# Routed expert tiles of 128 slots in place of 256, with one bank of PSUM for the up products and six tiles in flight

**Profile.** One profiled execution on the slowest core, in us unless ns is written; L12 is line 12 of the kernel. 1 busy time (PEld: TensorE's weight loads), 2 busy tenths in 40 slices (PEclk: granted clock), 3 DMA queues, 4 the chain that ended last, 5 costly groups with the idle time before them and its releaser, 6 DMA issues.

```text
span 954.8 us, 15329 instructions
## 1 busy us (share of the span) xinstructions
PE 830.9 (87%) x3941; PEld 554.7 (58%) x3941; DVE 682.2 (71%) x1797; ACT 591.0 (62%) x1139; POOL 340.4 (36%) x329
## 2 busy tenths in 40 slices
...
GB/s 315 205 198 174 178 140 172 137 100 151 147 258 160 165 197 185 201 132 129 181 214 124 207 215 159 125 265 108 182 161 185 229 172 123 79 122 100 101 73 38
DMA packets 133589, 155.34 MB, mean 163 GB/s; under 512 B 13569, under 2 KB 89089, under 8 KB 133505
## 3 DMA queue, kind: packets, MB, share of 16 engines
...
## 4 chain that ended last, share of the span: by engine, by line
PE 43%; DVE 8%; ACT 7%; issue 7%; DMA 5%; POOL 5%; SPq 1%; POOLq 0%; DVEq 0%; ACTq 0%
PE bank L823 6%; PE bank L797 6%; PE bank L780 5%; PE bank L785 4%; POOL yg L1536 4%; PE bank L947 4%; PE bank L913 3%; DMA ys<-y_tile 2%; PE bank L854 2%; PE bank L901 2%; ACT relu L1130 2%; PE bank L887 2%; PE bank L924 2%; DMA gates<-gate_scratch 2%; PE bank L849 1%
## 5 line engine op out<-in xcount | busy, mean ns | idle before, releaser
L1536 POOL DMA_INDIRECT yg<-ys,index x128 | 129.5, 1011 | 147.3 <-DMA ys<-y_tile 110.5
L1522 POOL DMA_INDIRECT xs<-xn,index x128 | 130.7, 1021 | 107.4 <-DVE expert_of L1318 70.5
L1362 DVE TENSOR_TENSOR hid_m<-hid_m,bank 128x512 f32<-128x512 f32 x99 | 66.7, 684 | 76.8 <-PE bank L785 61.0
L1130 ACT ACTIVATE relu<-bank 128x512 bf16<-128x512 f32 x192 | 106.2, 606 | 17.6 <-PE bank L924 8.0
L797 PEld LDWEIGHTS bank<-w_tile,hid_m 128*128 128x128 f32 x792 | 99.4, 194 | 23.0 <-issue 14.6
L797 PE MATMUL bank<-w_tile,hid_m 128*128 128x128 f32 x792 | 106.7, 282 | 6.2 <-DVE hid_m L1362 3.8
L780 PE MATMUL bank<-xg,w_tile 128*128 128x256 f32 x396 | 104.0, 385 | 7.9 <-issue 5.1
L1474 DVE TENSOR_TENSOR hid<-relu 128x512 bf16<-128x512 bf16 x192 | 79.2, 424 | 43.0 <-ACT relu L1130 38.2
L785 PE MATMUL bank<-xg,w_tile 128*128 128x256 f32 x396 | 101.6, 379 | 0.0
L1551 POOL TENSOR_TENSOR rstd<-var,minus_half 128x4 f32<-128x4 f32 x32 | 35.5, 1110 | 181.0 <-DVE var L1189 180.8
L1048 ACT ACTIVATE hid_m<-bank 128x512 f32<-128x512 f32 x99 | 59.0, 598 | 62.1 <-PE bank L780 61.8
...
## 6 DMA issues: line engine op xcount, KB each, us to landing
...
gates<-gate_scratch SPq DMA_DIRECT2D x128, 256.0 KB, 4.3
...
```

Source lines behind the costliest of these rows:

```text
L1130: activation(relu16[:, k % 2], Z.bank(name, b)[:], ACT.Relu).then_inc(relu16_done, 1)
L1362: TT(hid_m[:, j % HID_RING], hid_m[:, j % HID_RING], Z.bank("m_up", j, 1)[:], ALU.mult).then_inc(mul_m_done, 1)
L1522: nc.gpsimd.indirect_dma_start(out=xs_dram[g % 2], out_offset=bass.IndirectOffsetOnAxis(ap=at, axis=0), in_=xn0[:, b % XN, n, :], in_offse ...
L1536: nc.gpsimd.indirect_dma_start(out=yg[:, b % 2, c, n, :], out_offset=None, in_=ys_dram[g % 2][0:rows], in_offset=bass.IndirectOffsetOnAxis ...
```

**Old kernel.**

| | before |
|---|---|
| median of the runs | 956.65 us |
| the profiled execution's own time | 956.62 us |
| span of its trace | 954.8 us |
| PE busy | 830.9 us (87%) |
| DVE busy | 682.2 us (71%) |
| ACT busy | 591.0 us (62%) |
| POOL busy | 340.4 us (36%) |
| DMA moved | 155.34 MB, mean 163 GB/s |
| chain that ended last, PE's share | 43% |

**Reference program.**

```python
scores = softmax(xt @ Wr)                       # 8 experts, H = 128, D = 256
topk_w, topk_idx = top_k(scores, 2)
topk_w = topk_w / (topk_w.sum(-1, keepdims=True) + 1e-20)
g = silu(einsum('th,ehd->etd', xt, Wg))
u = einsum('th,ehd->etd', xt, Wu)
out_all = einsum('etd,edh->eth', g * u, Wd)     # only the two chosen experts of a token count
out = sum(out_all[topk_idx, tok, :] * topk_w[..., None], 1)
out = out + (silu(x @ Sg) * (x @ Su)) @ Sd      # shared expert
```

**Patch.** A tile has 128 slots. The number of tiles is 23 + 39 + 39 + 39 + 23 = 163 in place of 15 + 23 + 23 + 23 + 15 = 99, so 20,864 slots are worked on in place of 25,344. The four up products of a tile (128 columns each) lie in one bank; one wait and one signal replace two, and the bank is free when VectorE's product has read it. Six tiles' weights, slots, hidden values and results are kept in place of four, and four transposed inputs in place of three. The orders of all five queues are new; a few lines of TensorE's are shown.

```diff
-SLOTS = 256
+SLOTS = 128
-XN, W_RING, HID_RING, XG_RING = 11, 4, 4, 3
+XN, W_RING, HID_RING, XG_RING = 11, 6, 6, 4
 ORDER = {
     "pe": """
...
-        r_up.34 s_down.2 a_xt.6 a_logits.7 s_up0.15 m_xt.3 m_xt.0 m_xt.4 r_up.26 m_up.71 m_up.30 m_down.4 m_down.5
-        m_up.26 m_xt.7 m_xt.3 m_up.10 m_down.4 m_up.52 m_xt.7 a_xt.3 s_up1.64 m_down.1 m_down.5 m_up.70 m_xt.3
...
+        s_up1.34 a_xt.2 s_down.6 a_logits.7 s_up0.10 r_up.35 m_xt.4 m_xt.2 m_up.6 m_up.7 m_xt.1 m_xt.4 m_xt.2
+        s_up1.03 m_down.5 m_down.1 m_up.4 m_up.6 m_up.2 m_down.7 m_xt.0 m_xt.5 m_xt.1 a_xt.4 m_up.3 m_up.7 m_up.0
...
-        hid_m = sb("hid_m", [P, HID_RING, T])
+        hid_m = sb("hid_m", [P, HID_RING, 2 * SLOTS])
...
-                ("m_up", silu_m_done, 1, (1,)), ("a_xt", x0t_done, 1, (1,)), ("a_logits", logit_done, 1, (1,)),
+                ("m_up", mul_m_done, 1, (1,)), ("a_xt", x0t_done, 1, (1,)), ("a_logits", logit_done, 1, (1,)),
...
-        Z.emptied_by["m_up", 1] = mul_m_done, 1, 1
...
             def m_up(j):
-                r = j % W_RING
-                g, u = Z.bank("m_up", j), Z.bank("m_up", j, 1)
+                r, z = j % W_RING, Z.bank("m_up", j)
                 pe.wait_ge(*Z.emptied("m_up", j))
                 pe.wait_ge(xg_done, upto(xg_done, j, 1))
                 pe.wait_ge(w_tile_in[r], 16 * (j // W_RING + 1))
-                for h in range(2):
-                    last = matmul(g[:, h * SLOTS:(h + 1) * SLOTS], w_tile[:, r, h * P:(h + 1) * P], xg[:, j % XG_RING],
+                for c in range(4):
+                    last = matmul(z[:, c * SLOTS:(c + 1) * SLOTS], w_tile[:, r, c * P:(c + 1) * P], xg[:, j % XG_RING],
                                   start=True, stop=True)
-                last.then_inc(Z.full, 1)
-                pe.wait_ge(*Z.emptied("m_up", j, 1))
-                for h in range(2):
-                    last = matmul(u[:, h * SLOTS:(h + 1) * SLOTS], w_tile[:, r, HID0 + h * P:HID0 + (h + 1) * P],
-                                  xg[:, j % XG_RING], start=True, stop=True)
                 last.then_inc(Z.full, 1)
...
             def m_xt(j):
-                act.wait_ge(Z.full, Z.filled("m_up", j - XG_RING, 1) if j >= XG_RING else 0)
+                act.wait_ge(Z.full, Z.filled("m_up", j - XG_RING) if j >= XG_RING else 0)
...
             def m_silu(j):
-                activation(hid_m[:, j % HID_RING], Z.bank("m_up", j)[:], ACT.Silu).then_inc(silu_m_done, 1)
+                activation(hid_m[:, j % HID_RING], Z.bank("m_up", j)[:, 0:2 * SLOTS], ACT.Silu).then_inc(silu_m_done, 1)
...
             def m_mul(j):
-                dve.wait_ge(Z.full, Z.filled("m_up", j, 1))
-                TT(hid_m[:, j % HID_RING], hid_m[:, j % HID_RING], Z.bank("m_up", j, 1)[:], ALU.mult).then_inc(mul_m_done, 1)
+                u = Z.bank("m_up", j)[:, 2 * SLOTS:4 * SLOTS]
+                TT(hid_m[:, j % HID_RING], hid_m[:, j % HID_RING], u, ALU.mult).then_inc(mul_m_done, 1)
```

More of the change, by code:

```diff
@@ new lines @@
+        a_logits.1 m_up.7 m_up.4 r_up.26 m_down.3 m_down.5 s_up0.01 s_up1.74 g_count.2 a_xt.6 s_down.3 a_logits.5
+        s_up0.07 s_up1.14 r_up.62 t_st.3 a_xt.5 a_logits.0 s_up1.17 s_down.6 b_xt.2 r_up.35 b_v.04 b_q.6 b_qs.2 b_k.3
+        b_ks.5 b_su0.6 b_su1.0 b_gt.4 t_st.2 s_up0.63 b_sd.0 b_s1.5 b_s02.2 b_s3.4 a_xt.6 a_logits.1 b_u0.6 b_u1.5
+        b_ur0.2 b_u2.4 b_u3.6 b_ur1.5 b_pt0.1 b_pt1.2 b_pt2.1 b_d0 b_pv.4 b_d1 c_u4.2 c_u5.1 c_ur2.6 c_u6.5 b_xt.4
+        c_u7.2 c_ur3.1 b_q.4 b_v.63 b_qs.5 b_k.4 b_ks.2 b_su0.5 b_su1.1 c_d2 b_s1.4 b_s02.2 b_gt.6 b_s3.3 b_sd.5
@@ new lines @@
+        m_xt.1 m_xt.6 m_up.1 c_d3 m_up.6 m_xt.4 m_xt.2 m_up.3 m_xt.4 b_pt0.0 b_pt1.1 b_pt2.0 b_u0.1 b_u1.0 b_ur0.1
+        b_u2.0 b_u3.2 b_ur1.4 b_pv.1 b_d0 b_d1 c_out.0 m_down.2 m_down.4 m_down.6 m_up.1 m_up.3 m_down.2 m_xt.0
+        c_u4.4 m_up.6 m_down.7 c_u5.1 c_ur2.2 c_u6.0 c_u7.4 c_ur3.3 m_xt.7 m_xt.1 m_up.2 m_down.7 c_d2 m_up.1 m_xt.6
+        m_xt.0 m_xt.7 s_down.4 c_d3 m_down.3 m_down.6 m_up.0 m_up.7 c_out.2 m_up.1 m_xt.4 m_xt.5 r_up.36 m_up.4
+        m_up.5 s_up0.36 g_count.3 m_down.2 m_down.0 m_down.7 m_down.1 m_down.2 m_xt.4 m_xt.0 m_xt.5 m_up.7 m_xt.1
@@ new lines @@
+        m_xt.2 s_up1.40 m_down.5 m_up.1 m_up.2 m_up.7 m_up.6 m_down.5 m_down.1 m_down.4 m_down.2 a_xt.7 m_xt.5 m_xt.6
+        m_xt.1 a_logits.0 m_up.4 m_up.2 m_up.7 m_xt.5 m_xt.6 s_down.1 m_down.3 m_down.0 m_down.5 m_up.6 m_up.4
+        m_down.2 m_down.7 m_xt.1 m_xt.3 m_xt.0 m_up.5 m_xt.6 m_xt.4 r_up.27 m_down.1 m_up.3 m_up.0 m_up.6 m_up.4
+        m_xt.5 s_up0.27 m_down.1 m_down.5 m_down.3 m_down.0 a_xt.6 m_up.4 a_logits.1 m_xt.5 m_xt.3 m_xt.0 m_xt.6
+        m_up.1 m_up.5 s_up1.30 m_down.6 m_down.4 m_down.1 m_up.2 m_up.5 m_down.3 m_xt.7 m_down.6 m_up.0 m_xt.4
@@ new lines @@
+        s_down.1 m_down.2 m_up.3 m_xt.5 m_xt.7 m_xt.6 m_xt.4 m_up.0 m_down.1 m_up.2 m_down.5 m_up.7 m_down.6 m_up.3
+        m_down.4 r_up.10 m_down.5 s_up0.26 s_up1.74 m_xt.3 m_xt.1 m_up.0 m_up.5 a_xt.2 m_down.7 m_xt.3 m_xt.1 m_xt.0
+        m_xt.6 s_down.4 a_logits.2 m_up.7 m_down.3 m_up.1 m_up.0 m_up.6 m_xt.2 s_up0.54 m_down.3 m_down.7 m_down.2
+        m_down.1 m_up.5 t_st.0 m_xt.6 m_xt.3 m_xt.7 m_down.2 m_up.1 m_xt.4 m_xt.5 r_up.63 m_up.7 m_down.0 m_up.2
+        m_down.4 m_up.5 m_up.6 m_xt.1 s_up1.30 a_xt.7 b_xt.4 m_down.1 b_v.25 b_q.6 b_qs.4 b_k.7 b_ks.1 b_su0.3
@@ new lines @@
+        b_su1.2 b_gt.5 a_logits.3 m_down.6 b_sd.4 m_down.2 m_up.7 b_s1.1 b_s02.5 b_s3.3 m_xt.6 m_xt.2 s_down.0 m_up.6
+        m_up.2 b_u0.0 b_u1.1 b_ur0.5 b_u2.3 b_u3.0 b_ur1.1 b_pt0.5 b_pt1.3 b_pt2.0 b_d0 b_d1 b_pv.5 m_down.7 m_down.1
+        m_down.3 m_xt.0 c_u4.6 m_up.2 c_u5.5 c_ur2.7 c_u6.1 c_u7.3 c_ur3.0 t_st.6 m_xt.5 m_up.5 m_down.2 m_xt.2
+        m_xt.7 m_xt.6 m_up.1 m_up.2 m_up.7 m_xt.6 c_d2 g_count.3 c_d3 m_up.0 b_xt.6 c_out.4 b_v.56 b_q.4 b_qs.1 b_k.5
+        b_ks.6 b_gt.4 b_su0.1 b_su1.4 m_down.5 m_down.6 b_s1.1 b_s02.2 b_s3.7 b_sd.0 m_down.4 m_down.5 m_down.6
@@ new lines @@
+        m_xt.4 m_xt.5 m_up.6 b_u0.4 m_up.5 b_u1.1 b_ur0.2 b_u2.7 b_u3.4 b_ur1.1 b_pt0.2 b_pt1.7 b_pt2.4 b_d0 b_d1
+        b_pv.2 m_down.6 m_down.1 m_xt.7 r_up.45 m_up.2 m_xt.6 s_up0.17 m_up.3 s_up1.45 a_xt.6 m_down.1 m_down.4
+        c_u4.2 c_u5.3 c_ur2.7 a_logits.6 s_down.1 c_u6.4 c_u7.5 c_ur3.2 m_xt.6 t_st.3 m_xt.7 c_d2 m_xt.1 m_xt.4
+        m_up.5 m_up.6 c_d3 m_up.7 m_up.1 m_xt.4 r_up.23 c_out.0 m_down.4 m_up.5 m_down.2 m_down.3 m_down.4 m_xt.0
+        m_xt.6 m_xt.7 m_up.1 b_xt.2 m_down.3 b_v.40 b_q.6 b_qs.7 b_k.5 b_ks.2 b_su0.3 b_gt.4 b_su1.0 a_xt.6 m_up.3
@@ new lines @@
+        b_sd.7 b_s1.5 b_s02.4 b_s3.2 a_logits.0 m_down.1 m_down.6 m_up.3 m_xt.0 m_xt.1 m_xt.6 b_u0.0 m_up.1 b_u1.6
+        b_ur0.5 b_u2.3 b_u3.4 b_ur1.2 m_down.0 m_up.6 m_up.0 b_pt0.5 b_pt1.3 b_d0 b_pt2.4 m_down.5 b_pv.1 b_d1
+        m_down.3 s_up0.42 s_up1.56 c_u4.1 c_u5.3 c_ur2.0 c_u6.4 c_u7.2 c_ur3.5 m_down.1 t_st.3 m_xt.1 m_up.1 s_down.6
+        c_d2 m_xt.0 m_xt.4 m_xt.2 m_xt.6 m_up.5 m_up.0 m_up.3 m_up.4 c_d3 m_down.2 m_down.6 m_xt.1 m_xt.5 r_up.72
+        b_xt.6 c_out.1 m_down.5 m_down.0 b_v.34 b_q.7 b_qs.2 b_k.6 b_ks.5 b_gt.0 b_su0.1 b_su1.3 m_down.4 m_up.7
@@ new lines @@
+        b_sd.2 b_s1.0 b_s02.6 b_s3.1 m_down.5 m_up.3 m_xt.4 s_up0.75 m_up.4 b_u0.7 b_u1.3 b_ur0.0 b_u2.6 b_u3.5
+        b_ur1.1 m_down.7 m_xt.3 s_up1.73 b_pt0.4 b_pt1.0 b_pt2.6 m_down.4 b_pv.0 b_d0 b_d1 m_up.6 s_down.4 m_down.5
+        c_u4.1 c_u5.7 c_ur2.0 c_u6.3 c_u7.6 c_ur3.4 t_st.5 m_xt.1 c_d2 m_xt.7 m_xt.0 m_xt.3 m_up.6 c_d3 m_up.4 m_up.1
+        m_up.7 m_xt.0 r_up.35 c_out.2 m_down.0 b_xt.6 m_down.4 b_v.35 b_q.2 b_qs.1 b_k.6 b_ks.7 b_su0.0 b_su1.4
+        b_gt.3 m_down.5 m_down.0 b_sd.2 m_up.4 b_s1.1 b_s02.3 b_s3.6 m_xt.5 m_xt.0 m_xt.7 m_up.5 m_up.0 m_up.7
@@ new lines @@
+        m_down.4 b_u0.1 b_u1.3 b_ur0.5 b_u2.0 b_u3.6 b_ur1.1 b_pt0.3 b_pt1.4 b_pt2.5 b_d0 b_pv.7 m_down.3 m_down.4
+        b_d1 m_down.5 m_xt.0 m_xt.6 c_u4.1 m_up.7 m_up.3 m_down.4 c_u5.5 m_down.0 c_ur2.6 c_u6.1 c_u7.7 c_ur3.4
+        t_st.3 m_xt.5 c_d2 m_xt.0 m_xt.6 m_up.1 c_d3 m_up.7 m_up.4 m_xt.5 m_xt.0 g_count.6 m_up.3 c_out.2 m_down.5
+        m_down.0 m_up.1 b_xt.7 m_down.5 b_v.20 b_q.4 b_qs.3 b_k.1 b_ks.7 b_su0.5 b_su1.2 m_down.0 m_down.6 b_gt.5
+        b_sd.2 m_xt.4 m_xt.5 m_up.0 m_up.3 m_xt.6 m_xt.1 m_xt.4 b_s1.7 b_s02.5 b_s3.6 m_down.1 m_down.4 m_up.0 m_up.3
@@ new lines @@
+        t_st.2 m_xt.6 c_d2 m_up.5 c_d3 m_up.3 m_xt.4 m_xt.0 m_xt.7 m_up.6 m_up.2 c_out.1 m_down.4 m_down.0 m_up.7
+        b_xt.5 m_down.3 b_v.41 b_q.0 b_qs.6 b_k.2 b_ks.7 b_su0.5 b_gt.3 b_su1.4 m_down.1 m_down.0 t_st.5 b_sd.6
+        b_s1.3 b_s02.2 b_s3.4 b_u0.7 b_u1.1 b_ur0.0 b_u2.5 b_u3.3 b_ur1.2 b_xt.4 b_pt0.7 b_pt1.1 b_pt2.4 b_d0 b_pv.0
+        b_d1 b_q.7 b_v.14 b_qs.5 b_k.3 b_ks.2 b_su0.0 b_su1.1 b_gt.4 c_u4.0 c_u5.7 c_ur2.5 b_sd.1 c_u6.3 c_u7.4
+        c_ur3.2 c_d2 b_s1.0 b_s02.7 b_s3.5 c_d3 c_out.3 b_u0.4 b_u1.2 b_ur0.6 b_u2.0 b_u3.7 b_ur1.5 t_st.3 b_pt0.4
@@ L126 @@
+        c_ur2.2 c_u6.5 c_u7.3 c_ur3.7 c_d2 c_d3 c_out.4 b_xt.6 b_v.25 b_q.3 b_qs.7 b_k.0 b_ks.1 b_gt.4 b_su0.6
```

(102 more changed lines are left out.)

276 lines of the change are left out of this document (80 added, 196 removed).

**Forecast.** TensorE was taken to bound the kernel where the tiles run. Savings of about 51 and 5 us gave about 901 us; with 14 us taken back, 42 us saved gave 914 us, range 893 to 942.

**Effect.** Run time went down by 0.58%.

Over 18 runs the changed kernel takes 950.51 us (946.3 to 956.39), the kernel before 957.09 us beside it. The ratio is 0.9942, 95% interval 0.992 to 0.9964: 0.6% faster, where 4.5% was forecast, and outside the forecast range of 893 to 942 us. The profiled span is 948.1 us, against 954.8.

What follows compares the result with a forecast made beforehand.

Steps and rivals of the forecast that it cites:

- took a quarter back: Whole span: 14 of 56 us saved withheld for stretches without tile matmuls, added waits and extra weight loads.
- the forecast 56 us: TensorE's whole forecast saving before any was taken back: about 51 us on expert weights and some 5 us on transposes.
- the forecast's own mark of 0.5%: Whole kernel time: chances 0.84 of faster by over 0.5%, 0.06 within, 0.10 slower.
- That TensorE bounds the kernel where the tiles run: Tile stretches: TensorE sets the time, busy 114.51 of 120 us from 265 to 385 us; other engines have room.
- The size of the saving: Tile work on TensorE: 17.7% fewer slots save about 51 of 286 us, and some 5 us on transposes.
- The extra traffic: Tile weight loads: 64 x 384 KB adds 25 MB; dense stretch rises from 23 to about 28 MB, 257 GB/s.
- Silu, copies and VectorE's product: ScalarE and VectorE tile work: Silu 59 to 61 us; copies and product within some 20 us in all.
- The other side: Dense stretches: late weight loads cost TensorE about 0.4 us at each of 163 tiles, about 965 us; slower had chance 0.10.

**Why the prediction was wrong.**

The main cause: TensorE time taken off the tiles does not come off the end one for one. The kernel before, with half of each down product left out and nothing else changed, was busy on TensorE for 36.5 us less, and its span was only 14.2 us shorter (39%; 27 to 51% by the interval of its runs); the other 22 us became waiting. The change freed 30.4 us of TensorE time, and the span is 6.7 us shorter. At 39% the 30.4 us give 11.9 us; less about 5.4 us, which 25 MB more of weight loads cost the kernel before, that is 6.5 us. The two terms are not known so well that this agreement shows much. The stronger evidence is the kernel before with a like saving (28.8 us) and 25 MB more of weight loads: it took 0.9944 of its time, the change 0.9942, and TensorE was idle for 148.4 us in the one and 147.6 in the other.

The forecast had two terms wrong, the share of the freed time that reaches the end and the amount that is freed. Either alone would have left the time within the range: the forecast took a quarter back, and three quarters of 30.4 us give about 934 us, and 39% of the forecast 56 us, less 5.4 us of traffic, about 940 us (estimates from the numbers above). That the change is faster was forecast, but the 0.6% is what two errors left over, and its interval, 0.4 to 0.8%, includes the forecast's own mark of 0.5%.

Point by point:

- **That TensorE bounds the kernel where the tiles run.** This is the step that failed. It was read from one dense stretch of 120 us, 114.51 us busy, and carried to the whole span with a quarter taken back, where about three fifths had to be. It did not hold in the dense stretch either: between the second and the third layer 1 block, where TensorE was busy for 152.8 of 164.4 us, leaving out half of each down product took off 13.1 us of TensorE work and 5.8 us of time. TensorE then reached the down product before VectorE had the tile's hidden values ready, and its wait for them grew from 0.3 to 4.3 us. In the stretch with nine layer 1 blocks among the tiles, 14.9 us less of TensorE work gave 4.0 us; the new waiting there is spread over many steps (GpSimd's rotation, the normalised and transposed inputs, the tiles' hidden values, the activations on ScalarE), and no single wait grew by more than 2.2 us. Each engine works through a fixed list, so shorter tile work makes TensorE wait earlier for the next step. A busy share of 87% did not show it. The share of TensorE in the chain that ended last would not have told it either: it was 43% before, 45% with the products left out, where 39% came through, and 34% with a down product computed once more, where 79% did. The Trainium skill, "Perfetto Trace Analysis", section "Identifying the Most-Contended Engine", says that TensorE's matmul busy share is not a good measure of how close a kernel is to the roofline, because pipelined matmuls look smaller in the trace. No run here tests that reason; what the runs show of the busy share is another weakness, that at 87% only 39% of the freed time came through.

- **The size of the saving, 51 us on the expert weights and 5 on the transposes.** Too large: 30.3 and 0.6 us were measured (transposes 33.34 to 32.72 us). It took records of 128 columns (0.135 us) to cost nearly the same per column as records of 256 (0.263 us). That is right for the records: in the trace of the kernel before, those of a step start 0.112 us apart with 128 columns and 0.216 us with 256 (medians). What it left out is the part of a tile that does not shrink with its slots. By all matmuls on expert weights, a tile cost 286.23 / 99 = 2.89 us and costs 255.96 / 163 = 1.57 us, not half of it. If a tile has a fixed part and a part that doubles with its slots, that is 0.25 us fixed, times 64 more tiles = 16 us. It isn't the clock: at a granted clock of 1.00 the figures are 2.83 us (57.69 us for 326 records, 16 to a tile) and 1.57 us (52.20 us for 399, 12 to a tile).

- **The extra traffic.** The mechanism was right: 64 more loads of 384 KB raised the traffic from 155.34 to 175.15 MB (the rest fell by 5 MB), in the dense stretch 245 GB/s came of the 257 forecast (from 26 old tiles there, where 402 records at 16 to a tile are 25), the gates arrive later (VectorE's wait 8.0 to 13.8 us), and TensorE waits 8.8 us for tile weights. Its size was modest: with 25 MB added the kernel before took 1.0056 of its time, about 5.4 us; cutting the changed kernel's weight traffic back saved about 10 us. The two intervals overlap, at 6 to 9 us. One difference is on record: among the layer 1 blocks VectorE waits 10.0 us for the gates in the kernel before with the traffic added and TensorE 1.8 us for what VectorE makes of them, in the changed kernel 13.8 and 11.1. The changed kernel hands more of the delay on to TensorE; with the 10 us in place of 5.4 the sum above would come to 2 us and not 6.5.

- **Silu, copies and VectorE's product.** Right: 61.0 and 63.3 us, and the copy of results 41.7 us in place of 36.6.

- **The other side, about 965 us if weight loads came late.** They did come late at times, 13 waits of TensorE with 8.8 us in all, far from the 0.4 us at each of 163 tiles beyond the saving that it needed.
